# Last mixture of a fused kernel: deeper ring for gathered rows, later and wider blank rows, one program for the tail

## The edit

- xg has eight buffers in place of four; a load waits for the result of the tile eight before. y keeps its four.
- The blank slots are no longer sent from a row of zeros and a column of numbers between the loads of x. VectorE zeroes parts of the weight buffers w1, w3 and w2 after batches 1, 2 and 3, GpSimd writes the numbers in, and three transfers send whole rows of 257 words, behind the last load of x and ahead of the experts' weights, which wait for them.
- In a load or store of a batch a partition holds four consecutive tokens, where it held tokens 128 apart.
- The tail stands in the first program. x is loaded again into w1 after the last tile's first products, the results are loaded four batches deep into w3, and GpSimd adds x for batch b - 1 after the scale of batch b.

The core of the diff:

```diff
     RING = 4
+    XRING = 8
+    DEEP = 4
+    BLANK = (TILES + 2) // 3
...
-        xg = sc.sb("xg", [P, RING, W_ROW])
+        xg = sc.sb("xg", [P, XRING, W_ROW])
...
-        rows_of = lambda a: a.rearrange("(b t p) d -> b p t d", t=NT, p=P)
+        rows_of = lambda a: a.rearrange("(b p t) d -> b p t d", t=NT, p=P)
+        rows_in = lambda a: a.rearrange("b (p t) d -> b p t d", t=NT)
+        blanks = [(i * BLANK, min((i + 1) * BLANK, TILES), t.rearrange("p a d -> p (a d)")[:, 0:BLANK * W_ROW]
+                   .rearrange("p (i d) -> p i d", d=W_ROW)) for i, t in enumerate((w1, w3, w2))]
+        parts = w3.rearrange("p a d -> p (a d)")[:, 0:DEEP * TOP * NT * D]\
+            .rearrange("p (b i t d) -> p b i t d", b=DEEP, i=TOP, t=NT)
+        xres = w1.rearrange("p a d -> p (a d)")[:, 0:NB * NT * D].rearrange("p (b t d) -> p b t d", b=NB, t=NT)
...
-            return xall[:, 8 * (b % 2) + 4 * i:8 * (b % 2) + 4 * i + NT, 0:D]
-
-        def store(sp, b):
-            sp.wait_ge(z["x_out"], b + 1)
-            sp.dma_start(rows(dst)[b], x_in[:, b % 2, :, :]).then_inc(x_stored[b % 2], 16)
+            return parts[:, b % DEEP, i, :, :]
...
-                    sp.dma_start(x_in[:, b % 2, :, :], rows(src)[b]).then_inc(x_ready[b % 2], 16)
+                    sp.dma_start(x_in[:, b % 2, :, :], rows_in(src)[b]).then_inc(x_ready[b % 2], 16)
...
-                    if b == 1:
-                        sp.wait_ge(z["consts"], 5)
-                        sp.dma_start(slots_d.rearrange("(i p) d -> p i d", p=P)[:, :, 0:D],
-                                     zrow[:, :].unsqueeze(1).to_broadcast([P, TILES, D])).then_inc(z["spare_in"], 16)
-                        with nc.allow_non_contiguous_dma(reason="a row number for each slot"):
-                            sp.dma_start(slots_d.rearrange("(i p) d -> p i d", p=P)[:, :, D:],
-                                         spare[:, :].bitcast(F32).unsqueeze(2)).then_inc(z["spare_in"], 16)
+                sp.wait_ge(z["blank"], 6)
+                for first, end, t in blanks:
+                    sp.dma_start(slots_d[first * P:end * P, :].rearrange("(i p) d -> p i d", p=P), t[:, 0:end - first, :])\
+                        .then_inc(z["spare_in"], 16)
+                sp.wait_ge(z["spare_in"], 16 * 3)
                 for e in range(E):
                     for t, many_w, k in ((w1, "L3_ffn_w1", KD), (w3, "L3_ffn_w3", KD), (w2, "L3_ffn_w2", JH)):
                         sp.dma_start(t[:, e * k:(e + 1) * k, :],
                                      w[many_w][e].rearrange("(k p) h -> p k h", p=P)).then_inc(z["w_in"], 16)
                 sp.wait_ge(z["sent"], 16 * TOP * TT)
                 for j in range(TILES):
-                    if j >= RING:
-                        sp.wait_ge(y_sent[j % RING], 16 * (j // RING))
-                    sp.dma_start(xg[:, j % RING, :], slots_d[j * P:(j + 1) * P, :]).then_inc(xg_in[j % RING], 16)
+                    if j >= XRING:
+                        sp.wait_ge(y_sent[j % RING], 16 * ((j - XRING) // RING + 1))
+                    sp.dma_start(xg[:, j % XRING, :], slots_d[j * P:(j + 1) * P, :]).then_inc(xg_in[j % XRING], 16)
+                sp.wait_ge(z["t_gu_ps"], TILES)
+                for b in range(NB):
+                    sp.dma_start(xres[:, b, :, :], rows_in(src)[b]).then_inc(xr_in, 16)
+
+                def load_parts(b):
+                    for i in range(TOP):
+                        sp.dma_start(part(i, b), rows_of(done_d[i * T:(i + 1) * T, :])[b]).then_inc(y_in[b % DEEP], 16)
+
+                for i in range(RING):
+                    sp.wait_ge(y_sent[i], 16 * len(range(i, TILES, RING)))
+                for b in range(DEEP):
+                    load_parts(b)
+                for b in range(NB):
+                    if b + DEEP < NB:
+                        sp.wait_ge(z["sum_ready"], 3 * b + 2)
+                        load_parts(b + DEEP)
+                    sp.wait_ge(z["x_out"], b + 1)
+                    sp.dma_start(rows_in(dst)[b], xres[:, b, :, :]).then_inc(x_stored, 16)
+                sp.wait_ge(x_stored, 16 * NB)
...
+                    if 1 <= b <= 3:
+                        nc.vector.memset(blanks[b - 1][2], 0.0).then_inc(z["blank"], 1)
...
+                dve.wait_ge(z["pch"], TOP)
+                for b in range(NB):
+                    dve.wait_ge(y_in[b % DEEP], 16 * TOP * (b // DEEP + 1))
+                    if b == 0:
+                        dve.wait_ge(z["sh_ready"], NB)
+                    for i in range(TOP):
+                        if i:
+                            dve.wait_ge(z["sum_ready"], 3 * b + i)
+                        for t in range(NT):
+                            last = nc.vector.scalar_tensor_tensor(shared(b)[:, t, :], part(i, b)[:, t, :],
+                                                                  best[i][:, b * NT + t:b * NT + t + 1],
+                                                                  shared(b)[:, t, :], ALU.mult, ALU.add)
+                        last.then_inc(z["sum_ready"], 1)
+                    dve.wait_ge(z["sum_ready"], 3 * b + 2)
+                    if b >= 2:
+                        dve.wait_ge(z["y_scale"], 3 * (b - 1))
+                    for t in range(NT):
+                        last = nc.vector.bn_stats(stat[:, b % 2, t, :], shared(b)[:, t, :])
+                    last.then_inc(z["sum_ready"], 1)
+                    dve.wait_ge(z["sum_ready"], 3 * b + 3)
+                    for t in range(NT):
+                        last = nc.vector.bn_aggr(mv[:, b % 2, t, :], stat[:, b % 2, t, :])
+                    last.then_inc(z["y_var"], 1)
...
+                for b in range(NB):
+                    act.wait_ge(z["y_scale"], 3 * (b + 1))
+                    for t in range(NT):
+                        last = nc.scalar.activation(shared(b)[:, t, :], shared(b)[:, t, :], ACT.Identity,
+                                                    bias=nm[:, b % 2, t:t + 1], scale=rstd[:, b % 2, t:t + 1])
+                    last.then_inc(z["yn_ready"], 1)
...
-                    pe.wait_ge(xg_in[j % RING], 16 * (j // RING + 1))
+                    pe.wait_ge(xg_in[j % XRING], 16 * (j // XRING + 1))
...
+                def add_rows(b):
+                    pool.wait_ge(z["yn_ready"], b + 1)
+                    nc.gpsimd.tensor_tensor(xres[:, b, :, :], xres[:, b, :, :], shared(b), ALU.add).then_inc(z["x_out"], 1)
...
+                by_batch = token[:, :].rearrange("p (b t) -> p b t", t=NT)
+                nc.gpsimd.iota(by_batch, [[L, NB], [1, NT]], base=0, channel_multiplier=NT)
...
+                    if b == 3:
+                        pool.wait_ge(z["blank"], 3)
+                        for first, end, t in blanks:
+                            ids = t[:, 0:end - first, D:].rearrange("p i a -> p (i a)").bitcast(U32)
+                            nc.gpsimd.iota(ids, [[P, end - first]], base=TOP * T + first * P, channel_multiplier=1)\
+                                .then_inc(z["blank"], 1)
+                pool.wait_ge(z["spare_in"], 16 * 3)
...
+                pool.wait_ge(z["tile_ready"], 1)
+                for i in range(TOP):
+                    nc.gpsimd.tensor_scalar(best[i][:, :], best[i][:, :], TOP / (TOP + 1.0), None, ALU.mult)\
+                        .then_inc(z["pch"], 1)
                 for j in range(TILES):
                     pool.wait_ge(z["t_y_ready"], j + 1)
                     pool.indirect_dma_start(out=done_d, in_=y[:, j % RING, :], in_offset=None,
-                                            out_offset=bass.IndirectOffsetOnAxis(ap=xg[:, j % RING, D:].bitcast(U32), axis=0))\
+                                            out_offset=bass.IndirectOffsetOnAxis(ap=xg[:, j % XRING, D:].bitcast(U32), axis=0))\
...
-                for i in range(RING):
-                    pool.wait_ge(y_sent[i], 16 * len(range(i, TILES, RING)))
-
-        with nc.Block() as block:
-            @block.sync
-            def _(sp):
-                for b in range(NB):
-                    if b >= 2:
-                        sp.wait_ge(x_stored[b % 2], 16 * (b // 2))
-                    for i in range(TOP):
-                        sp.dma_start(part(i, b), rows_of(done_d[i * T:(i + 1) * T, :])[b]).then_inc(y_in[b % 2], 16)
-                    sp.dma_start(x_in[:, b % 2, :, :], rows(src)[b]).then_inc(xr_in[b % 2], 16)
-                    if b >= 1:
-                        store(sp, b - 1)
-                store(sp, NB - 1)
-                for i in range(2):
-                    sp.wait_ge(x_stored[i], 16 * NB // 2)
-
...
                     pool.wait_ge(z["y_var"], b + 1)
+                    if b >= 2:
+                        pool.wait_ge(z["yn_ready"], b - 1)
...
-                    pool.wait_ge(xr_in[b % 2], 16 * (b // 2 + 1))
-                    pool.wait_ge(z["yn_ready"], b + 1)
-                    nc.gpsimd.tensor_tensor(x_in[:, b % 2, :, :], x_in[:, b % 2, :, :], shared(b), ALU.add)\
```

(36 more changed lines are left out.)

## What the kernel has to compute

```python
logits = xf @ w_router
scores = jax.nn.softmax(logits, axis=-1)
expert_weights, expert_indices = jax.lax.top_k(scores, TOP_K)
cw = jnp.zeros((T, NUM_EXPERTS), dtype=xf.dtype)
cw = cw.at[jnp.arange(T)[:, None], expert_indices].add(expert_weights)
h = jax.nn.silu(jnp.einsum('td,edh->teh', xf, w1)) * jnp.einsum('td,edh->teh', xf, w3)
y = jnp.einsum('teh,ehd->ted', h, w2)
moe_out = jnp.einsum('te,ted->td', cw, y)
shared = jax.nn.silu(xf @ ws1) * (xf @ ws3) @ ws2
out = shared / (TOP_K + 1) + moe_out * (TOP_K / (TOP_K + 1))
# the block itself: x = x + layernorm(out(layernorm(x)))
```

## Baseline

| What | us |
|---|---|
| median of three runs | 6065.6 |
| the profiled execution, its own time | 6065.81 |
| its span | 6064.0 |
| first instruction of this stage | 5106.27 |
| first transposition of the tile stage | 5402.8 |
| last transfer of results issued | 5953.74 |
| first load of the second program | 5962.57 |

### Profiler output for the unedited kernel

The page is one execution under the profiler, slowest core; times in us unless marked ns, Lnnn a source line. Parts: engine busy times, 40 slices in busy tenths (PEclk is TensorE's granted clock), DMA queues, the critical chain, the costliest instruction groups (busy, mean ns, idle before and its releaser), DMA issues. The chain is left out here.

```text
span 6064.0 us, 60052 instructions
## 1 busy us (share of the span) xinstructions
PE 4382.8 (72%) x19954; PEld 2593.0 (43%) x19954; DVE 2872.0 (47%) x5069; ACT 1779.5 (29%) x3169; POOL 2079.3 (34%) x2131
## 2 busy tenths in 40 slices
PE   5696788558888827927888587677777774887772
PEld 2664576235555517913444344222222221554441
DVE  4512631234444474235665122798888885211113
ACT  3112412222222211224555121444444442111111
POOL 3422122222222214631222112477777774311112
PEclk9766866789999968968999798778777787799996
DMA  4611330120000056944443111112111114401113
GB/s 105 222 52 40 107 102 27 63 70 11 21 10 21 10 167 198 292 140 115 116 116 80 58 38 50 56 60 66 63 63 63 60 61 111 144 28 34 35 33 122
DMA packets 385563, 489.79 MB, mean 81 GB/s; under 512 B 80599, under 2 KB 292375, under 8 KB 381191
## 3 DMA queue, kind: packets, MB, share of 16 engines
q1 hardware_dynamic: 369622, 456.36, 25.0%
q0 software_dynamic: 15696, 30.33, 1.8%
HBM read 359.38 MB, written 127.21 MB: 80 GB/s over the span
## 5 line engine op out<-in xcount | busy, mean ns | idle before, releaser
L2439 PE MATMUL mamba_pS<-mamba_hC,ident 128*128 128x512 f32 x1024 | 676.9, 760 | 290.5 <-POOL mamba_hC L2535 289.4
L2535 POOL TENSOR_TENSOR mamba_hC<-mamba_h_t,mamba_cb 128x512 f32<-128x512 f32 x512 | 665.4, 1303 | 362.5 <-DVE mamba_h_t L2157 349.3
L2157 DVE TENSOR_TENSOR_SCAN mamba_h_t<-mamba_pD,mamba_dB 128x512 f32<-128x512 f32 x512 | 623.8, 1219 | 61.9 <-ACT mamba_pD L2313 58.4
L2439 PEld LDWEIGHTS mamba_pS<-mamba_hC,ident 128*128 128x128 f32 x1024 | 209.4, 230 | 645.5 <-POOL mamba_hC L2535 561.0
L2313 ACT ACTIVATE mamba_pD<-mamba_delta,mamba_a_neg 128x512 f32<-128x512 f32 x512 | 345.6, 688 | 405.9 <-DVE mamba_h_t L2157 405.6
L2149 DVE TENSOR_TENSOR mamba_dB<-mamba_e_t,mamba_pB 128x512 f32<-128x512 f32 x512 | 341.8, 667 | 13.2 <-PE mamba_pB L2430 10.4
L1533 DVE TENSOR_REDUCE mha_nmax<-mha_pM 128x1 f32<-128x384 f32 (+3 forms) x352 | 217.2, 638 | 222.7 <-PE mha_pM L1815 220.3
L1192 POOL TENSOR_SCALAR mqa_prob<-mqa_prob,mqa_rinv 128x128 f32<-128x128 f32 (+3 forms) x256 | 136.0, 531 | 423.7 <-DVE mqa_rinv L1087 423.7
L709 DVE TENSOR_TENSOR top_x_in<-top_x_in,top_bank 128x512 f32<-128x512 f32 x71 | 48.9, 688 | 458.7 <-ACT top_x_in L772 458.7
L934 POOL DMA_INDIRECT top_done<-top_y,top_xg x71 | 67.8, 954 | 559.0 <-ACT top_y L760 551.1
L1652 ACT ACTIVATE mha_prob<-mha_pW 128x512 f32<-128x512 f32 (+1 forms) x352 | 190.7, 561 | 232.2 <-PE mha_pW L1833 230.3
(11 more groups left out here) (559 smaller groups left out, 9428.2 us busy)
## 6 DMA issues: line engine op xcount, KB each, us to landing
mamba_cb<-mamba_c SPq DMA_DIRECT2D x256, 256.0 KB, 3.1
expert_w<-in_L_ffn_W SPq DMA_DIRECT2D x48, 1024.0 KB, 5.8
delta_shared<-delta_w SPq DMA_DIRECT2D x64, 576.0 KB, 4.6
mha_qkT<-mha_parts_d SPq DMA_DIRECT2D x96, 256.0 KB, 6.6
delta_w<-delta_wst SPq DMA_DIRECT2D x32, 576.0 KB, 2.8
expert_w<-in_L_ffn_W SPq DMA_DIRECT2D x48, 256.0 KB, 6.3
top_w<-in_L_ffn_w SPq DMA_DIRECT2D x24, 512.0 KB, 10.4
top_xg<-top_slots SPq DMA_DIRECT2D x71, 128.5 KB, 2.0
```

The source lines that it names most:

```text
L2157: nc.vector.tensor_tensor_scan(h_t[:, n % RB, :], pD[n % 2][:, :], dB[:, n % RB, :], 0.0, ALU.mult, ALU.add).then_inc(z["scan_ready"], 1)
L2439: nc.tensor.matmul(pS[i][:, :], c.ident[:, :], hC[:, n % RB, :], start=(s == 0), stop=(s == NS - 1))\
L2535: nc.gpsimd.tensor_tensor(hC[:, n % RB, :], h_t[:, n % RB, :], cb[:, r % RC, :], ALU.mult)\
```

## Forecast, written ahead of the run

The prediction took TensorE to bound the tiles, with waits for rows, and loads of x and the tail to lie on the same path: 117 + 35 + 35 = 187, so 6065.6 - 187 = 5878 us, range 5856 to 5906.

## Timing with the edit

The edit saved 3.2% of the run time.

The changed kernel took 5875.33 us (median of four runs, 5868.41 to 5890.16), the kernel before on the same chip 6068.65 us (6063.34 to 6077.51): a ratio of 0.9683 (95% interval 0.9661 to 0.9706), 3.2% faster. The profiled execution has a span of 5873.5 us, 190.5 less than before.

What follows compares the result with a forecast made beforehand.

Steps and rivals of the forecast that it cites:

- loop of about 5 us: Tiles: with four buffers a load needs the result of tile j - 3 landed; eight allow it some 25 us.
- The tiles were put at 117 us: Last stage's tiles: TensorE's wait for the next tile's rows, 116.6 us in all, goes; 117 us taken off.
- The loads of x were put at 35 us: Loads of x: the third batch's idle time falls from 42.70 to 3.99 us, 39 us; 35 taken off after fills.
- the held queue: Loads of x: the row numbers hold the sync queue for 31.62 us, ahead of the third batch.
- up to 8 us lost for the fills on VectorE: Loads of x: zeroing the weight buffers on VectorE gives back up to 8 us of the 39 us.
- The tail was put at 35 us: Tail: from the last issue of results to the end, 110 us becomes 75 us; 35 us taken off.
- The eight batches on VectorE: Tail: eight batches at 6.4 to 7.3 us each, multiply-add at 5.46 beside GpSimd's addition plus 1.8 for statistics.
- 3 us to land: Start of the tail: 3 us for the last results to land, before 6 us for the first load.
- The finish was given 11 us: End of the tail: 11 us to finish after the eight batches on VectorE.
- The way to the other side: Tiles: TensorE without idle time gets half its clock, rounds take 12.1 us, time 6298 us; slower by over 0.2%: 0.03.

## Afterwards

### Why the prediction was right, and where its terms were off

**The main cause.** TensorE bounded the tile part, but every round of it waited for the next tile's rows. With four buffers the load of a tile needs the results of the tile four before, and these are made only one round ahead: products, copy, results (2.41 us to land) and load (2.00 us) form a chain of 7.72 us, one per round, where TensorE's work is 5.8 us. The prediction's loop of about 5 us is the part of this chain outside TensorE, 5.1 us from the end of the products to the next transposition. A fifth buffer, added alone to the kernel before, took the tiles from 550.9 to 417.8 us and the kernel to 0.9778 of its time (0.9756 to 0.9800); taking the changed kernel back to four buffers brought the tiles back to 554.3 us and the kernel to 6003.4 us. That is 133 of the stage's 195.5 us.

**The tiles were put at 117 us and gave 133.** The step at fault took only the idle time (116.6 us) off and left TensorE's work at 6.05 us a round. That work shrank as well, from 432.08 to 415.84 us, or 16.2 us. Of these, 1.7 us lie in one round of the kernel before, where TensorE had stood still for 2.78 us, the longest wait for a tile: its granted clock was 0.60 in the mean from 5808 to 5812, between its two levels, and products that take 1.89 and 3.60 us elsewhere took 3.51 and 3.72. The rest is some 0.2 us a round. After a stop the two transpositions take 0.44 us, without one 0.38, and in the changed kernel the next round's transposition starts at 5773.56, before the 3.60 us of products that began at 5770.13 are over. A stop costs the idle time and the overlap with it. The profile models the ends of the products, so this split is rough; the 16.2 us themselves are also gone from the length of the part.

**The loads of x were put at 35 us and gave 33.4.** The reason held: with the blank slots sent between the loads again, the first tile came 39.5 us later. But the prediction spoke of the held queue alone, and that is one of two halves: the row numbers held it for 31.62 us, and the load of the third batch, issued at 5142.59, then took 20.6 us to land, where the median load of a batch took 4.0. The prediction reckoned up to 8 us lost for the fills on VectorE; without the fills, and with the old two transfers behind the loads, this part was 8.2 us shorter still in one run.

**The tail was put at 35 us and gave 29.** The eight batches on VectorE were sized well: 53.6 us from 5803.22 to the last statistics at 5856.81, within the 51 to 58 foreseen. They had taken 82.2 us. With the results loaded two batches deep in place of four they took 63.0, so depth makes 9.4 us of the gain; the other 19.2 go, by the traces, to loads that no longer wait for a store to land. What was too small in the sum were its two ends.

The last results were given 3 us to land and took 6.0, from their issue at 5792.24 to 5798.30; before, those of every tile took 2.4. The early loads of x, 4 MB issued from 5785.39 on, were still moving then: from 5790 to 5795 the transfer engines were busy for a share of 0.99, at 356 GB/s. That these loads held the results up is read from the trace; no run moved them.

The finish was given 11 us and took 16.7, from the last statistics to the end of the span; the kernel before had taken 13.7. The last addition of x ended 6.6 us after the last statistics in both. The 3 us more come behind it: when the last store has landed, the sync engine waits 3.3 us for TensorE's queue at the close of the program, where it waited 0.2 us before. Why TensorE's queue comes late there is not shown.

**The sum.** 16 us too little for the tiles, 2 too much for the loads and 6 too much for the tail cancel in part: 187 foreseen, 195.5 measured in the stage and 193.3 between the medians. That the time lay within 3 us of 5878 is in part luck: it owes something to this, and something to the kernel before, which took 3 us more than the 6065.6 the sum began with.

**The way to the other side did not come.** The prediction named a TensorE held to half its clock once it no longer paused. Its granted clock in the tiles was 1.00 after the change, the upper level of 2.4 GHz, and 0.99 before it: the one fall in mid-stream, named above, followed the longest stop and not a stretch without one. It stood at 0.50, 1.2 GHz, in both kernels during the loads of x, where TensorE was busy 41.65 of 109 us before and 40.91 of 75 after.

### What to carry to other kernels

Where a buffer is freed by a result that leaves the chip, follow one round of the timeline from the load through the result's landing to the next load: if that chain is longer than the work of the rounds that the ring leaves it, it is the round. Count what the ring must cover before choosing its size: here one buffer of 128 KB more was enough, and eight did no better than five. A transfer that nothing needs soon goes behind those that something waits for; its form matters only if it stays on the path. A transfer that is moved must also be asked what it meets at its new place: the early loads of x were on the way when the last results were issued, and these landed after 6.0 us in place of 2.4.

### What the runs showed of the hardware that was not expected

A stop of TensorE cost more than its idle time: 1.67 us of waiting a round (116.6 us in 70 rounds) came with some 0.2 us more of TensorE work a round, and after the longest stop, 2.78 us, the granted clock fell to 0.60 over 4 us.

VectorE's fill of 6168 float32 words a partition shows as 5.20 us, but 1.23 us of idle time "issue" stands before each of the three. The Trainium skill, page "VectorE: DVE Perf Modes", section "Zero memsets can be issued as uint32 (trn2)", gives a memset one cycle per element, and its section "Specifications" a clock of 0.96 GHz; by that page a fill is estimated at 6.43 us. The trace agrees if the two are added: 1.23 + 5.20 = 6.43 us.

Eight multiply-adds of the tail take 3.38 us by themselves and 5.44 us beside GpSimd's addition of 2.58 us, which was foreseen, but in the changed kernel this comes in six of the eight batches. The Trainium skill, page "SBUF — State Buffer", section "Who interferes with whom", says that a VectorE instruction with two inputs in SBUF contends with a GpSimd instruction that reads SBUF, as they share a read port. The trace agrees: the multiply-adds, with two such inputs, lose 2.06 us to the addition.

9088 row numbers of 4 bytes, 35.5 KB in all, held the sync queue for 28.50 to 35.15 us in the kernels that send them by themselves; the 9.3 MB of zeros ahead of them held it for 0.43 to 0.62 us. They keep the transfer engines too: in the kernel before these were busy from 5152 to 5160 us and moved 8 GB/s.
